# Twelve row maxima joined through key differences, and early tiles given other places in TensorE's order

### Which function is being tuned?

```python
# x: (4, 2048, 256), 16 heads of 16 channels; xn is x after a layer norm
qk = xn @ W_attn;  q, k = heads(split(qk));  v = heads(xn);  scale = 1/4
y = softmax(causal(q @ k.T * scale)) @ v
e = v[:, :, 1:] - y[:, :, :-1]
qa = -leaky_relu(-q[:, :, 1:] * scale, 0.02)
ka = sigmoid(0.02 * heads(xn[:, :-1] @ W_k2) * scale)
y2 = tril(qa @ ka.T) @ e                      # a row of zeros ahead
attn = merge(y) @ W_proj + merge(y2) @ W_proj
# ffn, with xr and xk mixtures of xn and its row before
out = x + attn + sigmoid(xr @ W_r.T) * (square(relu(xk @ W_k.T)) @ W_v.T)
```

### What does the change do?

In chunk 2 one tile of queries (tile 2) and in chunk 3 two tiles (1 and 2) are "joined" for the second pair of heads of each cell: twelve joins of two heads. There the peaks of segment 1 are left out. Instead TensorE multiplies the queries by the difference of the keys of segments 1 and 0 (`rise`) into a score bank, ScalarE stores the positive part of that in a buffer (`stage`), and VectorE adds it to the scores of segment 0 and takes the maximum of the sum: s0 + relu(s1 - s0) is the larger of the two. The form of VectorE's instruction is the one it uses with the causal mask. GpSimd makes `rise` once, ahead of its other work of this stage, and joins have a place in the ring of score banks among the exponentials, 20 peaks ahead of their first use.

Early tiles and their sums get a lateness of 0.2 in the order instead of 0.0. The first twelve banks of inner products of the mix stage are no longer a step of the order: their first three units (`mix_first`) come directly behind the last product, in slot 0 and the second score bank, and the state is read out of PSUM by VectorE inside the first masks, behind the first tile's attention.

```diff
 
         units = [divmod(u, NQ) for u in range(ROUND * x, min(ROUND * (x + 1), UNITS))]
         if x == 0:
-            pe.wait_ge(start.consts, MixStart.MADE)
             wait(pe, "turned")
-            wait(pe, "state")
+            wait(pe, "exped")
         else:
             pe.wait_ge(am_done, START + min(ROUND * x, UNITS - ROUND))
         for i in range(QH):
@@ -969,15 +971,19 @@
                 if i == QH - 1:
                     last.then_inc(a_done, 1)
 
+    def turn(pe, k):
+        pe.wait_ge(y_done, START + k)
+        pe.wait_ge(out_done, START + k - 1)
+        for q in range(NQ):
+            last = nc.tensor.transpose(ybank[:, P * q:P * (q + 1)], mix.yraw[:, q, span(k)], ident[:, :])
+        last.then_inc(yt_done, 1)
+
+    def mix_first(pe):
+        early_inner(pe, 0)
+        wait(pe, "copied")
+        turn(pe, 0)
+
     def mix_tensor(pe):
-
-        def turn(k):
-            pe.wait_ge(y_done, START + k)
-            pe.wait_ge(out_done, START + k - 1)
-            for q in range(NQ):
-                last = nc.tensor.transpose(ybank[:, P * q:P * (q + 1)], mix.yraw[:, q, span(k)], ident[:, :])
-            last.then_inc(yt_done, 1)
-
 
...
@@ -1021,6 +1027,8 @@
 
         def update(k):
             pe.wait_ge(snew_done, START + k)
+            if k == 0:
+                pe.wait_ge(am_done, START + 2 * ROUND)
             errors = e[k % 2][:, :, :].rearrange("p a (b x) -> p a b x", x=EW)
             for g in range(CB):
...
@@ -1040,9 +1048,7 @@
             last.then_inc(p_done, 1)
 
         early_inner(pe, 1)
-        wait(pe, "copied")
-        turn(0)
-        wait(pe, "exped")
+        wait(pe, "state")
         carried(0)
         attended(0)
         apply(0)
...
@@ -1143,8 +1149,11 @@
             nc.vector.tensor_tensor(outt[k % OUTS][:, :], ybank[:, 0:C], mix.res[:, k, :],
                                     ALU.add).then_inc(out_done, 1)
 
-        masks(0, range(NQ))
+        masks(0, range(2))
         attention(0)
+        masks(0, range(2, 3))
+        keep_state()
+        masks(0, range(3, NQ))
         masks(1, range(NQ))
         for k in range(NT):
             if k + 1 < NT:
...
+    JOINED_PAIR = PAIR - 1
+    JOINED = {OWN_CHUNK: (2,), OWN_CHUNK + 1: (1, 2)}
+    STAGES = 2
+
+    def joined(g, i, h):
+        return i in JOINED.get(cells[g][0], ()) and h // SHARE == JOINED_PAIR
+
     def units(g):
         c, _ = cells[g]
 
@@ -1196,9 +1212,9 @@
         for i in range(TPC):
             for pair in range(PAIR):
                 heads = range(SHARE * pair, SHARE * (pair + 1))
-                found += [[(i, h, seg, 0)] for seg in range(c) for h in heads]
+                found += [[(i, h, seg, 0)] for seg in range(c) for h in heads if seg != 1 or not joined(g, i, h)]
                 found += [diagonal(i, h) for h in heads if diagonal(i, h)]
-        assert sum(len(unit) for unit in found) == TPC * QH * (c + 1)
+        assert sum(len(unit) for unit in found) == TPC * QH * (c + 1) - SHARE * len(JOINED.get(c, ()))
         return [("unit", g, unit) for unit in found]
 
 
@@ -1214,6 +1230,13 @@
     last_unit = {item[1]: w for w, item in enumerate(peaks) if item[0] == "unit"}
     first_unit = {item[1]: w for w, item in reversed(list(enumerate(peaks))) if item[0] == "unit"}
     turn_of = {item[1]: w for w, item in enumerate(peaks) if item[0] == "turn"}
+
+
+    joins = [(g, i) for g in range(NG) for i in JOINED.get(cells[g][0], ())]
+    join_units = {(g, i): [w for w, item in enumerate(peaks) if item[0] == "unit" and item[1] == g
+                           for j, h, seg, _ in item[2] if j == i and seg == 0 and cells[g][0] and joined(g, i, h)]
+                  for g, i in joins}
+    join_of = {w: join for join, found in join_units.items() for w in found}
 
 
     def column(n, h):
...
+    JOIN_AHEAD = 20
+    rungs = [(item, part) for item in ring for part in range(LATER_PARTS.get(item[0], 1))]
+    paced = [(at, rung) for at, rung in zip(paces(ring), rungs, strict=True)]
+    for g, i in joins:
+        at = join_units[g, i][0] - JOIN_AHEAD
+        x = next(x for x, (other, (_, part)) in enumerate(paced) if other > at and part == 0)
+        paced.insert(x, (at, (("join", g, i), 0)))
+    pace, ring = [at for at, _ in paced], [item for _, (item, part) in paced if part == 0]
+    ring_at = {item: r for r, item in enumerate(ring)}
+
 
     class Course:
...
-            if peak < len(peaks):
+            if peak < len(peaks) and ring_at.get(("join", *join_of.get(peak, ())), -1) < scored:
                 ready.append(("peak", peak, 0, -0.4 if dry_reduce else 0.0))
             if (scored < len(ring) and peak > FIRST_SCORES and (peak == len(peaks) or peak >= pace[rung])
                     and (ring[scored][0] != "exp" or product >= ring[scored][1] - 1)):
                 name, b, half = ring[scored]
                 if name == "exp":
                     ready.append(("scores", b, half, -0.1 if dry_exp else 0.1))
+                elif name == "join":
+                    if (b, half) in joins[:STAGES] or (peak > join_units[joins[joins.index((b, half)) - STAGES]][-1]):
+                        ready.append(("join", b, half, -0.1 if dry_exp or dry_reduce else 0.1))
                 else:
                     ready.append(("later", (name, b, half, part), 0, -0.1 if dry_exp else 0.1))
             if product < len(blocks) and ring_at["exp", product, 1] < scored:
                 ready.append(("product", product, 0, 0.2))
             if peak == len(peaks) and turned < min(NE, added + 3):
-                ready.append(("early_turn", turned, 0, 0.0))
+                ready.append(("early_turn", turned, 0, 0.2))
             if added < turned - 1 or added < turned == NE:
-                ready.append(("early_add", added, 0, 0.0))
-            if inner == 0 and added == NE and scored > KEYS_READ[1]:
-                ready.append(("inner", 0, 0, 0.2))
+                ready.append(("early_add", added, 0, 0.2))
             starts = [(start + late, x) for x, (*step, late) in enumerate(ready)
                       for start in [course.start(*step)] if start is not None]
             kind, which, half, _ = ready[min(starts)[1]]
             course.take(kind, which, half)
-            rung += kind in ("scores", "later")
...
         kst = [first.k] + [sb(f"kst{c}", [P, HP, CH], FP16) for c in range(1, CPB)]
         prob = [sb(f"prob{i}", [P, 2, CH]) for i in range(2 * PROBS)]
+        rise = sb("rise", [P, NQ, CH], FP16)
+        stage = [mix.vnext[:, TPC * i:TPC * (i + 1), :].rearrange("p a c -> p (a c)").rearrange(
+            "p (e t) -> p e t", t=CH) for i in range(STAGES)]
...
+        unread = sem("unread")
 
 
         abank = [bank[:, :].rearrange("p (i t) -> p i t", t=P) for bank in (*slot, score[1][:, 1, :])]
-        early_abank = [bank[:, :].rearrange("p (i t) -> p i t", t=P) for bank in slot]
-        mix_sync, mix_tensor, mix_gpsimd, mix_scalar, mix_vector, early_inner = mix_stage(
+        early_abank = [bank.rearrange("p (i t) -> p i t", t=P)
+                       for bank in (slot[0][:, :], score[1][:, 1, :], score[1][:, 0, :])]
+        mix_sync, mix_first, mix_tensor, mix_gpsimd, mix_scalar, mix_vector = mix_stage(
...
+                def join(g, i):
+                    c, n = cells[g]
+                    r = ring_at["join", g, i]
+                    if (g, i) == joins[0]:
+                        pe.wait_ge(rise_loaded, 16 * LOADS)
+                    if i == JOINED[c][0] and n == 0:
+                        pe.wait_ge(q_loaded[c], 16 * LOADS)
+                    pe.wait_ge(exp_done, START + r - 1)
+                    for e in range(SHARE):
+                        h = SHARE * JOINED_PAIR + e
+                        last = nc.tensor.matmul(score[r % 2][:, e, :],
+                                                qst[c % BUFS][rows_of(h), column(n, h), P * i:P * (i + 1)],
+                                                rise[rows_of(h), n, :], start=True, stop=True)
+                    last.then_inc(scored, 1)
+
                 def product(b):
                     g, j = blocks[b]
...
@@ -1787,8 +1873,12 @@
                         turn(which) if peaks[which][0] == "turn" else peak(which)
                     elif kind == "scores":
                         scores(which, half)
+                    elif kind == "join":
+                        join(which, half)
                     elif kind == "product":
                         product(which)
+                        if which == len(blocks) - 1:
+                            mix_first(pe)
                     elif kind == "later":
                         name, f, u, part = which
                         later_keys(f, part) if name == "keys" else later_values(f, u, part)
@@ -1796,8 +1886,6 @@
                         last_step(pe, which)
                     elif kind == "early_turn":
                         early_turn(which)
-                    elif kind == "inner":
```

(110 more changed lines are left out.)

27 lines of the change are left out of this document (18 added, 9 removed).

### What did one profiled run look like?

How to read it: one execution, slowest core, us unless ns; L and a number is a source line. 1 busy time by engine, 2 the same in 40 slices (tenths; PEclk the granted TensorE clock), 3 DMA queues, 4 the chain that set the end, 5 groups by cost and what they waited for, 6 DMA issues and landing times.

```text
span 526.8 us, 10938 instructions; the slowest of 8 cores (523.7 to 526.8 us)
## 1 busy us (share of the span) xinstructions
PE 483.8 (92%) x4108; PEld 193.3 (37%) x4108; DVE 437.5 (83%) x1155; ACT 321.3 (61%) x411; POOL 69.1 (13%) x115
## 2 busy tenths in 40 slices
PE   3999887999999999999998998998998999799996
PEld 1566542344233333232222313223223225225885
DVE  3985698999999999999999999999999993112773
ACT  2474514565676686978676675886886875594000
POOL 1742005011111100300000000000101003110322
PEclk9998897999999999999999999999999999899999
DMA  7669615200134000016050000002201005000001
GB/s 191 208 161 166 194 42 89 54 22 24 42 60 62 22 16 8 21 32 90 10 154 2 0 1 2 1 2 52 70 1 42 2 0 158 26 1 1 13 31 42
DMA packets 28167, 27.84 MB, mean 53 GB/s; under 512 B 3537, under 2 KB 27346, under 8 KB 28114
## 3 DMA queue, kind: packets, MB, share of 16 engines
q1 hardware_dynamic: 24770, 22.42, 18.1%
q10 hardware_dynamic: 2704, 2.62, 2.2%
q0 software_dynamic: 640, 2.10, 1.0%
HBM read 16.52 MB, written 10.49 MB: 51 GB/s over the span
## 4 chain that ended last, share of the span: by engine, by line
PE 43%; DVE 36%; issue 9%; ACT 6%; DMA 4%; SPq 1%; POOL 0%; POOLq 0%; DVEq 0%; ACTq 0%
DVE pmax L1964 24%; PE acc L1734 9%; DVE sums L1959 9%; PE slot L1680 8%; PE pbank L519 5%; ACT prob L1910 5%; PE score L1711 3%; PE pbank L452 2%; DMA earlier<-ka_scratch 2%; PE score L1016 2%; PE score L1745 2%; PE acc L1038 1%; DMA x_all<-x_in 1%; PE slot L987 1%; PE score L1758 1%
## 5 line engine op out<-in xcount | busy, mean ns | idle before, releaser
L1910 ACT ACTIVATE prob<-score 128x1024 f32<-128x1024 f32 (+3 forms) x320 | 269.9, 896 | 94.6 <-PE score L1711 49.8
L1964 DVE TENSOR_REDUCE pmax<-slot 128x1 f32<-128x512 f32 x384 | 239.6, 681 | 3.9 <-PE slot L1680 3.3
L1680 PE MATMUL slot<-kst,qst 64*128 64x512 f16 (+3 forms) x640 | 173.8, 352 | 12.7 <-DVE pmax L1959 5.7
L1711 PE MATMUL score<-qst,kst 64*128 64x512 f16 (+3 forms) x640 | 144.5, 353 | 6.8 <-ACT prob L1910 2.9
L1734 PE MATMUL acc<-prob,val 128*17 128x512 f32 (+3 forms) x1280 | 149.7, 540 | 0.4 <-ACT yt L1895 0.2
L1959 DVE CUSTOM_DVE_ANT_0 sums<-slot,mask_qk 128x256 bf16<-128x256 f32 (+3 forms) x256 | 111.9, 485 | 5.9 <-PE slot L1680 3.3
L1680 PEld LDWEIGHTS slot<-kst,qst 64*128 64x128 f16 x640 | 47.5, 94 | 179.1 <-DVE pmax L1964 115.5
L1711 PEld LDWEIGHTS score<-qst,kst 64*128 64x128 f16 x640 | 36.3, 94 | 39.1 <-ACT prob L1910 27.0
L1718 PE MATMUL score<-mask_kq,pick 64*128 64x64 f16 x512 | 41.1, 191 | 0.0
L1127 DVE TENSOR_TENSOR kst<-slot,strict 128x512 f32<-128x512 f32 x26 | 16.9, 684 | 26.4 <-PE slot L967 23.3
L1718 PEld LDWEIGHTS score<-mask_kq,pick 64*128 64x128 f16 x512 | 32.4, 96 | 10.2 <-issue 0.7
(11 more groups left out here) (160 smaller groups left out, 369.5 us busy)
## 6 DMA issues: line engine op xcount, KB each, us to landing
qst<-q_scratch SPq DMA_DIRECT2D x24, 128.0 KB, 5.9
kst<-k_scratch SPq DMA_DIRECT2D x18, 128.0 KB, 4.8
xn_scratch<-xn SPq DMA_DIRECT2D x4, 512.0 KB, 8.6
q_scratch<-part SPq DMA_DIRECT2D x8, 256.0 KB, 3.3
k_scratch<-part SPq DMA_DIRECT2D x8, 256.0 KB, 3.2
y_scratch<-yt POOLq DMA_DIRECT2D x8, 256.0 KB, 2.4
x_all<-x_in SPq DMA_DIRECT2D x3, 512.0 KB, 8.8
earlier<-y_scratch SPq DMA_DIRECT2D x3, 512.0 KB, 6.4
```

Source lines behind the costliest of these rows:

```text
L1680: last = nc.tensor.matmul(slot[w % SLOTS][:, at:at + wd], qst[c % BUFS][rows_of(h), column(n, h), P * i:P * (i + 1)], kst[seg][rows_of(h), ...
L1711: last = nc.tensor.matmul(score[r % 2][:, e, 0:wd], keys, qst[c % BUFS][rows_of(h), column(n, h), t0:CH], start=True, stop=not diag)
L1910: nc.scalar.activation(prob[(2 * b + half) % (2 * PROBS)][:, :, 0:wd], score[r % 2][:, :, 0:wd], ACT.Exp, scale=by).then_inc(exp_done, 1)
L1964: last = nc.vector.tensor_reduce(dst, src, AX.X, ALU.max)
```

### How long did it take before?

| what | us |
|---|---|
| time, median of 3 runs (lowest to highest) | 529.03 (528.23 to 530.02) |
| the profiled execution's own time | 528.58 |
| its span, slowest core (all cores 523.7 to 526.8) | 526.8 |
| TensorE matmul busy | 483.8 (92%) |
| VectorE busy | 437.5 (83%) |
| ScalarE busy | 321.3 (61%) |
| GpSimd busy | 69.1 (13%) |

### Faster or slower?

The edit saved 1.1% of the run time.

The changed kernel takes 523.86 us (median of 4 runs, 522.96 to 525.17), the kernel before 529.41 us on the same chip: a ratio of 0.9886, 95% interval 0.9855 to 0.9917. It is faster by 5.5 us, where 11.5 were forecast, and the time lies above the stated range of 513 to 523.

What follows compares the result with a forecast made beforehand. The prediction took VectorE to bound the kernel through the maxima, TensorE a near second, and ScalarE to be the limit in the last cell. It summed 529.0 - 8.5 - 5 + 2 = 517.5 us, range 513 to 523.

Steps and rivals of the forecast that it cites:

- VectorE sets the pace of the maxima, and joins shorten them: Maxima: VectorE is the limit; joining saves 0.43 us for each of 24 heads, 10.3 us in all, counted as 8.5.
- TensorE is even, a near second: Maxima: TensorE trades 24 peaks for as many join matmuls; TensorE and the order eat some gain, 10.3 to 8.5 us.
- the limit that the forecast had in it: Last cell: ScalarE is the limit, standing idle for 3.59, 2.31 and 2.17 us.
- The early tiles' later places give back about 5 us of ScalarE's waiting: Last cell: later places for the early tiles give back about 5 of 8.1 us of ScalarE's idle time.
- The moved inner products cost about 2 us: Behind the last product: first inner products, masks and state reading delay the first own tile, about 2 us lost.
- GpSimd's preparation costs nothing: Ahead of chunk 2: GpSimd's preparation lies well ahead of that chunk and costs nothing.
- The strongest way to the other side: At the joins: VectorE and ScalarE wait for one another, twelve cost over 1 us each, early tiles gain nothing: 532 us.

### Why was the prediction right in its direction and wrong in its size?

The kernel became faster by 5.5 us (529.41 to 523.86), where 11.5 were forecast. **The main cause of the shortfall is that the time won in the maxima was largely paid back in the last cell, as exponentials left behind with their scores and products.** With the joins alone, the maxima of chunks 2 and 3 ended 14.2 us sooner, and the last cell, from the last maxima to the last copy of the sums, grew from 42.7 to 52.9 us: 47 exponentials instead of 38 stood behind the last maxima, ScalarE worked there 40.5 us instead of 31.9, and TensorE 47.4 instead of 38.6.

- **VectorE sets the pace of the maxima, and joins shorten them: right, but under-sized.** A join was priced at 0.43 us saved for each head, from 0.82 us for an instruction with a second operand against 0.625 for a plain maximum. The 0.82 came from two instructions between which VectorE had waited; the second of them, with no wait behind it, is followed after 0.62 us (427.97 to 428.59 in the same rows). In an unbroken row a joined maximum takes 0.61 us, as a plain one does, so each head saves about 0.61 us and 24 heads 14.6. The maxima gained 3.8 us in chunk 2 and 10.4 in chunk 3, 14.2 in all, and not the 8.5 forecast.
- **"TensorE is even, a near second", of which 1.8 us were taken off the gain (10.3 to 8.5) and nothing put into the last cell: the step that failed.** That no work was taken from TensorE was seen, but not what follows. With the joins alone, TensorE's busy time over chunks 2 and 3 and the last cell fell by 1.8 us on core 3 (284.46 to 282.62) while the stretch fell by 4.1; in the changed kernel it fell by 3.6, half of it inner products moved out of the stretch, while the stretch fell by 11.1. TensorE took the peaks sooner and put scores and products off, which cost 10.2 us in the last cell with the joins alone, and 9.5 us (45.8 instead of 36.3) in the changed kernel against the same kernel without joins. There TensorE is busy 45.6 of 45.8 us, so ScalarE is no longer the limit that the forecast had in it.
- **Why TensorE put them off is shown only in part.** In the order a peak counts as 0.4 us sooner when VectorE is about to run dry. When this advantage was taken away, 38 exponentials stood behind the last maxima and the last cell took 36.7 us instead of 45.8, but chunk 3, with seven exponentials more, took 6.5 us longer. So the order decides on which side the work is done, and moving it did not make it free. As that kernel also did six exponentials ahead of chunk 2, where it lost 8.2 us, the runs do not part the want of room from the order's own share.
- **The early tiles' later places give back about 5 us of ScalarE's waiting: right, though the waits were read from one core unlike the rest.** The forecast counted 8.1 us in three waits of ScalarE, on core 1, where TensorE waited for a load and its clock then fell to 0.51; on the other seven cores the same three were 5.4 us (2.17, 1.79 and 1.43). Shorter waits of the cell gave back too: ScalarE's whole idle time in the last cell fell from 10.9 to 5.3 us. With no joins the last cell shrank from 42.7 to 36.3 us; with joins, putting the lateness back to zero made it grow from 45.8 to 52.1. In the changed kernel this gain is hidden under the nine added exponentials: 42.7 + 10.2 - 6.3 - 0.8 (inner products gone from there) = 45.8 us, instead of the 37.7 that a gain of 5 would have left.
- **The moved inner products cost about 2 us: the mechanism right, half the size.** From the last copy of the sums to the first copy of the mix stage the way grew from 4.6 to 8.7 us. 2.5 of it are the new order, with TensorE's wait of 2.10 us for VectorE's masks. The other 1.6, on three cores 2.7, are the fall of TensorE's clock to 0.50 behind that wait, which was not thought of: with eight matmuls of no use in the wait the clock stayed at 1.00, and all eight cores took 7.1 us.
- **GpSimd's preparation costs nothing: not quite.** With the joins the stretch up to the end of chunk 1 was 0.9 us longer, and 1.5 us longer with the joins alone; without them it was unchanged (98.7 us beside 98.6). Which part of the preparation or of the order does it was not tried.
- **The strongest way to the other side, VectorE and ScalarE waiting for one another at the joins, did not come:** the joined maxima waited 0.2 us in total for ScalarE's buffer. The 532 us given for it do not follow from its terms either: twelve joins at 1 us lost and 2 us for the mix stage are 543.

The terms put together: -14.2 in the maxima, +10.2 for the exponentials left behind, -6.3 for the early tiles' places and -0.8 for the inner products gone from the last cell, +4.1 into the mix stage, +0.9 up to the end of chunk 1 and +1.2 ahead of it, -4.9 us by medians of stretches beside -5.4 between the median spans.

### What carries over to other kernels?

When the engine that sets the pace is relieved and its close second is not, ask what the second will put off, and count it where it comes due: here the last cell, which grew by 10 us while the maxima shrank by 14. Take the price of an instruction from a row of them without a wait, start to start, and not from two that a wait may part, and read a wait on more than one core: the slowest was unlike the other seven. A wait made new on TensorE can cost more than its length, when the clock falls behind it; the granted clock of the window behind the wait tells.

### What did the runs show of the hardware that was not expected?

- A sum of two operands with a running maximum and an accumulator read (512 columns) has the same step as a plain maximum of 512 columns, 0.61 us from start to start, the read of 0.08 us lying under the next instruction.
- A wait in which TensorE worked 0.40 of 2.50 us was followed by a clock of 0.50 on seven of eight cores; the eighth kept 1.00. It made the same way 1.5 to 2.7 us longer, and 1.95 us of matmuls of no use in the wait removed it on all eight.
- The kernel before had such a fall on one core, in its last cell: 1.12 of 3.10 us of work, then a clock of 0.51 from 453.1 to 456.5, in a cell that took 2.7 us longer than on the other seven.
